# Linear attention in a four-layer kernel on eight cores: square sums by column groups, the query factor cancelled, off-diagonal decays by products, half of the last inverse level

## What was changed

Four things change. (1) The squares of k and q were summed by eight matmuls with one column each, with the squares as weights. Now a weight tile of ones, 32 columns wide, sums them with the squares as moving data, 256 wide, in four matmuls that each write another quarter of the partitions; ScalarE copies the rows out and two transposes turn them into columns. (2) The query's norm isn't multiplied in any more: it enters only as an addend under the root of the output norm, so that its factors, their squares and the last multiplication go. The sign moves into the last subtraction. (3) The block of decays below the diagonal is the product of a column of the first scan and a row of cumulated products, made once in the front and broadcast by the DMA as a third row; GpSimd multiplies. The second scan becomes the second half of the first. (4) The last level of the inverse computes the right half of its columns only; GpSimd copies the left half.

```diff
-        sp.wait_ge(self.s["kept"], 1)
+        sp.wait_ge(self.s["cumulated"], 2)
         for tt in range(self.NT):
-            sp.dma_start(self.scratch[tt // 2, :, tt % 2, :], self.turned[tt * 32:tt * 32 + 32, :]).then_inc(self.s_scratch, 16)
-        sp.wait_ge(self.s_scratch, 16 * self.NT)
+            sp.dma_start(self.scratch[tt // 2, :, tt % 2, :], self.rows[tt * 32:tt * 32 + 32, 0, :]).then_inc(self.s_scratch, 16)
+        for tt in range(1, self.NT, 2):
+            sp.dma_start(self.scratch[tt // 2, :, 2, :], self.rows[tt * 32:tt * 32 + 32, 1, :]).then_inc(self.s_scratch, 16)
+        sp.wait_ge(self.s_scratch, 16 * (self.NT + self.NT // 2))
...
-        self.nc.scalar.activation(self.turned[:, :], self.bank[:, 1, 0:P], ACT.Copy).then_inc(self.s["kept"], 1)
+        self.nc.scalar.activation(self.rows[:, 0, :], self.bank[:, 1, 0:P], ACT.Copy).then_inc(self.s["kept"], 1)
+
+    def vector_products(self, dve):
+
+        dve.wait_ge(self.s["kept"], 1)
+        self.nc.vector.tensor_tensor_scan(self.rows[:, 1, :], self.rows[:, 0, :], self.c["causal"][:, P:2 * P], 1.0, ALU.mult, ALU.add).then_inc(self.s["cumulated"], 1)
+        dve.wait_ge(self.s["cumulated"], 1)
+        self.nc.vector.memset(self.rows[:, 0, 0:1], 0.0).then_inc(self.s["cumulated"], 1)
...
-                        sp.wait_ge(s["scanned"], i * 4)
+                        sp.wait_ge(s["off_done"], i * 2)
                     sp.dma_start(aspread[:, :, :].rearrange("p (b j) n -> p b (j n)", b=2),
-                                 scratch[0][:, 2 * i:2 * i + 2, :, :].rearrange("b j t n -> b (j t n)").unsqueeze(0).to_broadcast([P, 2, 512])).then_inc(s["spread"], 16)
+                                 scratch[0][:, 2 * i:2 * i + 2, :, :].rearrange("b j t n -> b (j t n)").unsqueeze(0).to_broadcast([P, 2, 768])).then_inc(s["spread"], 16)
...
-            def rnorm(m, which):
-
-                pool.wait_ge(s["norm_done"], m * 2 + which + 1)
+            def rnorm(m):
+
+                pool.wait_ge(s["norm_done"], m + 1)
                 if m:
-                    pool.wait_ge(s["q_fac"], m)
-                o = 4 * which
-                g.tensor_tensor(rr[:, o:o + 4], norm[:, o:o + 4], c["mhalf"][:, 0:4], ALU.pow).then_inc(s["rnorm"], 1)
+                    pool.wait_ge(s["rk_cast"], m)
+                g.tensor_tensor(rr[:, :], norm[:, :], c["mhalf"][:, 0:4], ALU.pow).then_inc(s["rnorm"], 1)
+
+            def off_diagonal(m, b):
+
+                pool.wait_ge(s["scanned"], m * 4 + 2 * b + 2)
+                ks = slice(2 * b, 2 * b + 2)
+                g.tensor_tensor(D[:, ks, 256:384], aspread[:, ks, 256:384], D[:, ks, P - 1:P].to_broadcast([P, 2, P]), ALU.mult).then_inc(s["off_done"], 1)
+
+            def keep_left(n):
+
+                pool.wait_ge(s["t_kept"], n * TURNS + 5)
+                if n:
+
+                    pool.wait_ge(s["c2"], n)
+                g.tensor_copy(halves(flat(TR), 6, 0), halves(flat(T16), 6, 0)).then_inc(s["left_kept"], 1)
...
-                g.tensor_tensor(ogp[:, :], og[:, :], c["mhalf"][:, 0:8], ALU.pow).then_inc(s["gain_pow"], 1)
+                g.tensor_tensor(gain[:, :], og[:, :], c["mhalf"][:, 0:8], ALU.pow).then_inc(s["gain_done"], 1)
...
                 output(scale_rows)
-                ahead(rnorm, 0)
+                ahead(rnorm)
                 later(kqv_low)
                 output(wo_low)
+                ahead(off_diagonal, 0)
                 output(y_low)
+                ahead(off_diagonal, 1)
+                now(keep_left)
                 ahead(m16)
                 now(z_low)
-                ahead(rnorm, 1)
...
-            def norm_of(m, which):
-                act.wait_ge(s["ss_done"], m * 2 + which + 1)
-                a.activation(norm[:, 4 * which:4 * which + 4], bank[:, PB[which], 0:4], ACT.Identity, bias=c["eps6"][:, 0:1]).then_inc(s["norm_done"], 1)
+            def keep_sums(m):
+                act.wait_ge(s["ss_done"], m + 1)
+                a.activation(ssr[:, :], bank[:, PB[K], 0:256], ACT.Copy).then_inc(s["ss_kept"], 1)
+
+            def norms(m):
+
+                act.wait_ge(s["ss_turned"], m + 1)
+                if m:
+                    act.wait_ge(s["rnorm"], m)
+                sums = bank[:, PB[K], 256:512].rearrange("p (t w b r) -> p w t b r", t=2, w=2, b=2)[:, :, :, :, 0]
+                a.activation(norm[:, :].rearrange("p (b t) -> p t b", b=2), sums[:, 0, :, :], ACT.Identity, bias=c["eps6"][:, 0:1]).then_inc(s["norm_done"], 1)
+                if m >= 4:
+                    act.wait_ge(s["gain_in"], m - 3)
+                a.activation(qadd[:, m % 4, :, :, :], sums[:, 1, :, :].unsqueeze(3).to_broadcast([P, 2, 2, 2]), ACT.Identity, scale=128e-6,
+                             bias=c["eps10"][:, 0:1]).then_inc(s["qadd_done"], 1)
...
-                for g in range(2):
-                    ins = a.activation(TR[:, g, :], bank[:, XB[g], :], ACT.Copy)
-                ins.then_inc(s["t_kept"], 1)
+                a.activation(halves(flat(TR), 6, 1), packed(bank[:, XB[0], :], 6), ACT.Copy).then_inc(s["t_kept"], 1)
...
-                ahead(norm_of, 0)
-                ahead(norm_of, 1)
+                ahead(keep_sums)
                 solving(keep_first, 1)
+                ahead(norms)
...
-                v.tensor_tensor_scan(D[:, k, 0:256], aspread[:, k, :], seed[:, k, 0:256], 0.0, ALU.mult, ALU.add)
-                v.tensor_tensor_scan(D[:, k, 256:384], aspread[:, k, P:256], seed[:, k, 256:384], 0.0, ALU.mult, ALU.add).then_inc(s["scanned"], 1)
+                v.tensor_tensor_scan(D[:, k, 0:256], aspread[:, k, 0:256], seed[:, k, :], 0.0, ALU.mult, ALU.add).then_inc(s["scanned"], 1)
...
+                dve.wait_ge(s["off_done"], m * 2 + b + 1)
                 if b == 0:
-                    dve.wait_ge(s["scanned"], m * 4 + 4)
...
-                v.tensor_tensor(og[:, :], oss[:, :], f2[:, h % 2, :], ALU.mult).then_inc(s["gain_step"], 1)
-                dve.wait_ge(s["gain_step"], h + 1)
-                v.tensor_scalar(og[:, :], og[:, :], 1.0 / 128, 1e-6, ALU.mult, ALU.add).then_inc(s["gain_in"], 1)
-
-            def gain_of(h):
-                dve.wait_ge(s["gain_pow"], h + 1)
-                v.tensor_tensor(gain[:, :], ogp[:, :], factors(h), ALU.mult).then_inc(s["gain_done"], 1)
-
-            def q_factor(h):
-
-                dve.wait_ge(s["rnorm"], h * 2 + 2)
-                if h >= 2:
-                    dve.wait_ge(s["gain_done"], h - 1)
-                q = rr[:, 4:8].rearrange("p (b t) -> p t b", b=2)
-                for j in range(2):
-                    ins = v.tensor_scalar(fq[:, h % 2, :, :, j], q, -(128.0 ** -0.5), None, ALU.mult)
-                ins.then_inc(s["q_step"], 1)
-                dve.wait_ge(s["q_step"], h + 1)
-                v.tensor_tensor(f2[:, h % 2, :], factors(h), factors(h), ALU.mult).then_inc(s["q_fac"], 1)
+                dve.wait_ge(s["qadd_done"], h + 1)
+                if h:
+                    dve.wait_ge(s["gain_done"], h)
+                v.scalar_tensor_tensor(og[:, :], oss[:, :], 1.0 / 128, qadd[:, h % 4, :, :, :].rearrange("p t b j -> p (t b j)"), ALU.mult, ALU.add).then_inc(s["gain_in"], 1)
...
-                v.tensor_tensor(xs, bank[:, 6 + b, :].rearrange("p (t e) -> p t e", t=2), xs, ALU.add).then_inc(s["added"], 1)
+                v.tensor_tensor(xs, xs, bank[:, 6 + b, :].rearrange("p (t e) -> p t e", t=2), ALU.subtract).then_inc(s["added"], 1)
...
+                    dve.wait_ge(s["left_kept"], n)
...
+                        decays.vector_products(dve)
...
                 solving(solved, 1)
+                ahead(scan, 2)
                 output(gated, 0)
                 output(gated, 1)
-                ahead(scan, 2)
+                ahead(scan, 3)
...
-            def sums(m, which):
-
-                pe.wait_ge(s["sq_done"], m * 2 + which + 1)
-                pe.wait_ge(s["conv_done"], m * 4 + K + which + 1)
-                for tt in range(4):
-                    last = t.matmul(bank[:, PB[which], tt:tt + 1], sq[:, which, tt * P:tt * P + P], c["one"][:, 0:1], start=True, stop=True)
+            def sums(m):
+
+                pe.wait_ge(s["sq_done"], m * 2 + 2)
+                pe.wait_ge(s["conv_done"], m * 4 + K + 1)
+                if m == 0:
+                    pe.wait_ge(s["ones"], 1)
+                for which in range(2):
+                    for b in range(2):
+                        o = 32 * (2 * which + b)
+                        last = t.matmul(bank[o:o + 32, PB[K], 0:256], ones[:, :], sq[:, which, b * 256:b * 256 + 256], start=True, stop=True)
                 last.then_inc(s["ss_done"], 1)
 
+            def turn_sums(m):
+
+                pe.wait_ge(s["ss_kept"], m + 1)
+                for tt in range(2):
+                    last = t.transpose(bank[:, PB[K], 256 + tt * P:256 + tt * P + P], ssr[:, tt * P:tt * P + P], c["ident"][:, :])
+                last.then_inc(s["ss_turned"], 1)
+
             def rk_cast(m):
 
```

(69 more changed lines are left out.)

29 lines of the change are left out of this document (11 added, 18 removed).

## The computation

```python
qkv_conv = silu(causal_depthwise_conv(x @ W_qkv.T, conv_w))     # 4 taps
q, k, v = split(qkv_conv)                                        # 16 heads of q and k, 32 of v, width 128
_l2norm = lambda x: x * rsqrt(sum(x * x) + 1e-6)
q, k = _l2norm(q) / sqrt(128), _l2norm(k)
g, beta = -exp(A_log) * softplus(a + dt_bias), sigmoid(b)
def step(state, xs):                                             # over 256 positions
    state = state * exp(g_t)
    delta = (v_t - state @ k_t) * beta_t
    state = state + outer(k_t, delta)
    return state, state @ q_t
y = norm_w * o * rsqrt(mean(o * o) + 1e-6) * silu(z)
out = y @ W_out.T
```

## The kernel as it stood

| | us |
|---|---|
| time, median of 3 runs (lowest, highest) | 791.28 (790.29, 791.49) |
| the profiled execution, its slowest core (core 4) | 792.3 |
| spans of the eight cores in it | 780.0 to 792.3 |
| TensorE matmuls busy | 700.9 (88%) |
| TensorE weight loads busy (they overlap the matmuls) | 603.9 (76%) |
| VectorE busy | 590.4 (75%) |
| ScalarE busy | 441.8 (56%) |
| GpSimd busy | 368.0 (46%) |

### Its profile

The page is one execution under the profiler, slowest core; times in us unless marked ns, Lnnn a source line. Parts: engine busy times, 40 slices in busy tenths (PEclk is TensorE's granted clock), DMA queues, the critical chain, the costliest instruction groups (busy, mean ns, idle before and its releaser), DMA issues. The chain is left out here.

```text
span 792.3 us, 16027 instructions; the slowest of 8 cores (780.0 to 792.3 us)
## 1 busy us (share of the span) xinstructions
PE 700.9 (88%) x6177; PEld 603.9 (76%) x6177; DVE 590.4 (75%) x1100; ACT 441.8 (56%) x994; POOL 368.0 (46%) x362
## 2 busy tenths in 40 slices
PE   6995956589899999999999999999999988749996
PEld 4763845468788888888888888888888877737885
DVE  2683465587898998989989899898998953345554
ACT  2443426155776766676666767676576745315441
POOL 1332422234275574664745647556464453235540
PEclk9997976567999999999999999999999979968998
DMA  8700003214225044040340311302101000640000
GB/s 251 223 1 1 1 0 39 45 41 68 19 63 82 9 74 58 25 81 10 73 82 1 82 35 48 81 2 82 59 23 55 15 14 14 100 73 1 2 1 27
DMA packets 23259, 38.89 MB, mean 49 GB/s; under 512 B 4816, under 2 KB 11024, under 8 KB 22416
## 3 DMA queue, kind: packets, MB, share of 16 engines
q1 hardware_dynamic: 23184, 37.86, 22.6%
HBM read 37.26 MB, written 0.59 MB: 48 GB/s over the span
## 5 line engine op out<-in xcount | busy, mean ns | idle before, releaser
L1323 DVE SCALAR_TENSOR_TENSOR conv_out<-delta_banks,taps_head,conv_out 128x510 f32<-128x510 f32 (+2 forms) x192 | 139.4, 739 | 5.1 <-ACT conv_out L1138 3.1
L1400 DVE TENSOR_TENSOR y<-delta_banks,c_level 128x512 f16<-128x512 f32 x112 | 77.4, 691 | 29.7 <-PE delta_banks L1622 28.1
L1346 DVE TENSOR_TENSOR delta_matrices<-delta_banks,decay 128x768 f32<-128x768 f32 x64 | 58.3, 952 | 23.7 <-PE delta_banks L1571 22.4
L1054 POOL TENSOR_TENSOR y_cols_low<-XT,y_cols_high 128x1024 fp32r<-128x1024 f32 x14 | 33.1, 2367 | 80.1 <-ACT y_cols_high L1164 80.1
L1138 ACT ACTIVATE conv_out<-delta_banks,taps_head 128x512 f32<-128x512 f32 x64 | 43.6, 684 | 38.3 <-PE delta_banks L1532 38.3
L1229 ACT ACTIVATE x<-delta_banks 128x512 f16<-128x512 f32 x80 | 47.6, 595 | 30.4 <-PE delta_banks L1640 30.3
L1331 DVE TENSOR_TENSOR_SCAN decay<-decays_spread,decay_seeds 128x256 f32<-128x256 f32 x64 | 58.1, 908 | 4.4 <-DMA decays_spread<-decay_scratch 4.4
L1532 PE MATMUL delta_banks<-XT_high,w_kqv_high 128*128 128x512 f32 x128 | 57.1, 446 | 2.1 <-POOL w_kqv_low L1027 2.1
L1639 PEld LDWEIGHTS delta_banks<-y,t 128*128 128x128 f16 x640 | 45.6, 104 | 16.1 <-issue 9.7
L1639 PE MATMUL delta_banks<-y,t 128*128 128x64 f16 x640 | 52.8, 199 | 3.0 <-DVE y L1400 2.6
L1234 ACT ACTIVATE t<-delta_banks 128x512 f16<-128x512 f32 x80 | 48.1, 601 | 10.8 <-PE delta_banks L1640 10.8
(11 more groups left out here) (221 smaller groups left out, 2253.7 us busy)
## 6 DMA issues: line engine op xcount, KB each, us to landing
w_kqv_head<-in_w_in SPq DMA_DIRECT2D x16, 512.0 KB, 9.9
decays_spread<-decay_scratch SPq DMA_DIRECT2D x16, 512.0 KB, 8.5
w_z_head<-in_w_in SPq DMA_DIRECT2D x16, 256.0 KB, 4.4
w_out_head<-in_w_out SPq DMA_DIRECT2D x16, 256.0 KB, 7.2
up_words<-in_pg SPq DMA_DIRECT2D x1, 1024.0 KB, 9.7
up_words<-in_pu SPq DMA_DIRECT2D x1, 1024.0 KB, 12.7
up_words<-in_pd SPq DMA_DIRECT2D x1, 1024.0 KB, 15.2
delta_matrices<-in_sg SPq DMA_DIRECT2D x8, 128.0 KB, 5.8
```

The lines of the kernel that those rows point to most:

```text
L1323: v.scalar_tensor_tensor(acc[:, :, lag:256], raw[:, :, 0:256 - lag], cw[:, m % 2, ct, 3 - lag:4 - lag], acc[:, :, lag:256], ALU.mult, ALU. ...
L1346: v.tensor_tensor(MP2[:, m % 3, 2 * b:2 * b + 2, part, :], bank[:, PB[K + part], 0:384].unsqueeze(1).to_broadcast([P, 2, 384]), D[:, 2 * b ...
L1400: v.tensor_tensor(Y16[:, lv, :, :].rearrange("p g (b two s) -> p g b two s", two=2, s=1 << lv)[:, :, :, 0, :], bank[:, YB, :].rearrange("p ...
```

## Measured

The edit saved 2.5% of the run time.

The changed kernel takes 772.12 us (median of 4 runs, 769.59 to 774.75) against 791.38 us before (median of 4 too); the ratio is 0.9752, with a 95% interval of 0.9717 to 0.9787. The profiled executions are 770.5 us now (core 5) and 792.3 us before (core 4).

The account below looks back on a forecast made before the run. The prediction took TensorE's queue to bound the linear attention: 1.2 to 1.3 us saved a head over 15 heads, about 19 us. 791.3 - 19 + 3 (front) - 0.5 (drain) gave about 775 us, range 767 to 785.

Parts of the forecast that it names:

- TensorE's own queue sets the time, so terms count as they shorten it.: Linear attention: TensorE, busy 73.21 of 75 us, sets the time; a change counts as far as it shortens TensorE's queue.
- VectorE off the path: Linear attention: losing four scans of 0.40 us and five tiny factor operations a head on VectorE only thins short waits.
- The square sums save 1.0 us a head.: Linear attention: replacing eight one-column matmuls, about 1.7 us a head, by four on column groups and two transposes saves 1.0 us.
- The last level saves 0.2 us a head.: Last inverse level: eight matmuls go from 128 wide (0.61 us) to 64 wide (0.40 us), saving 0.2 us a head.
- The front loses 3 us.: Front: the spread decays' transfer, half larger and starting later, lands 4 us later; less 1.5 us of scans, about 3 us lost.
- The other side: TensorE waits 1.8 us a head for the longer norm chain.: Keys' norm, decays and inverse's left half: if TensorE waits 1.8 us more a head, 802 us; chance of slower 0.06.
- The drain returns 0.5 us.: Drain: the shorter gain chain returns about 0.5 us.

## Afterwards

### Why the prediction was right, and which of its steps were wrong

Forecast were 775 us, 767 to 785, faster; measured were 772 us. The number was right, most of the way to it was not, and that the two met was luck.

**The main cause.** Two things that have little to do with TensorE's amount of work account for nearly all of the 2.5%. With the square sums streaming 64 columns in place of one, and nothing else changed, the kernel before came to 0.9885 of its time: the stretches at half clock inside the steps went, and every step took 32.1 us. With VectorE's narrow scans (four a step, 0.40 us each) left out as well, so that a part of the result isn't computed, and TensorE's, ScalarE's and GpSimd's work otherwise untouched, it came to 0.9774 (0.9727 to 0.9821) and the step to 31.3 us. The whole change gives 0.9752 (0.9717 to 0.9787) and 31.1 us. So VectorE's relief, with TensorE's work left whole, gives 0.8 of the 1.0 us a step. Moving a hold-up without taking work away gave nothing: with GpSimd's 2.4 us subtraction placed where VectorE's first scan no longer meets it, the step stayed at 32.1 us, as the second scan then met GpSimd's next subtraction and took 1.60 us. What a step with no hold-up at all would take is open.

**"TensorE's own queue sets the time, so terms count as they shorten it."** This was the wrong step. TensorE was busy for 73.21 us of 75, but at the end of VectorE's chain in each undisturbed step it waited 0.67 us for the solved rows, and VectorE, at 69.21 us of 75, had run for 19 us ahead of that point with no pause over 0.2 us. TensorE's own work did shrink, by 1.5 us of busy time a step, a little more than the forecast's 1.2 to 1.3, but its idle time grew from 0.85 to 1.36 us a step. That its busy time fell doesn't tell what shortened the step; the run that left its work whole does. The prediction called VectorE off the path and its relief a thinning of short waits. With the four narrow scans put back alone into the changed kernel, the step grew from 31.1 to 33.1 us and the kernel became slower than the original, at a ratio of 1.0109; that is more than their own 1.6 us, since one of them was also held up by a GpSimd instruction for 2.1 us. TensorE's queue was the next limit close behind: without the narrow scans in the kernel before it was busy for 98.4% of the time.

**"The square sums save 1.0 us a head."** The mechanism was right: four groups of 32 columns run side by side, and eight passes of 256 columns took 0.64 us with the tail, where two batches of one-column sums had taken 1.7 us. The Trainium skill, page "TensorE: Matmul & The Clock Gate", Part 3, says that tiles on distinct column groups run at the same time; the trace agrees. But the saving didn't reach the step: the sums and the matmuls after them up to the gate took 3.14 us before and 3.33 us after, because the old batches had covered VectorE's and ScalarE's way to the rounded values. TensorE now waits 0.68 us there and 0.33 us for the copied sums, and comes to the solved rows 19.98 us into the step, where it had been ready for them at 20.03 us before. With the old sums put back alone into the changed kernel that section took 2.91 us. The step nevertheless grew from 31.1 to 31.7 us. VectorE's first scan then came behind GpSimd's subtraction for the next head's weights and took 2.45 us in place of 0.68 us, and TensorE waited 0.31 us for the solved rows again. That this hold-up is what made the 0.6 us is read from the timelines; no run isolates it.

**"The last level saves 0.2 us a head."** It saved 0.06 us by the starts, and with the whole level put back alone the step stayed at 31.1 to 31.2 us and the time was 769.65 us on another chip, no longer than the changed kernel's. The forecast took the difference of the durations, 0.61 less 0.40 us, where the distance to the next start counts: 0.60 us before and 0.54 us after.

**Not foreseen: the clock.** The page before already showed it: five steps of core 4 took 33.3 to 33.6 us in place of 32.1, each with a stretch at half clock (1.2 GHz) of some 3.4 us that began about 1 us behind the one-column sums. TensorE counted as busy there and ahead of it. Over the cores that is 3 to 5 steps at about 1.35 us each, 4 to 7 us. With 64 columns in place of one the stretches were gone; put back into the changed kernel, the one-column sums brought one to three a core.

**"The front loses 3 us."** It lost about 1.2 us, the cores' mean of the first step's start, which scatters by 5 us from core to core. The spread's landing grew from 8.5 to 9.1 us (medians of the pages) although it carries half as much again; the forecast let it grow with its bytes, by some 4 us with the later start.

**"The other side: TensorE waits 1.8 us a head for the longer norm chain."** It waits 0.33 us for the copied sums, and its transposes of the keys' norm show no wait on GpSimd.

**"The drain returns 0.5 us."** From the start of the last step to the next layer the cores' mean fell by 3.9 us, from 68.1 to 64.3 us. Some of it is that four cores before and one after had 13.7 us at half clock there, which cost those cores up to 6 us. No run isolates this, and with eight cores and one execution each it may in part be chance.

The sum came out because the errors cancelled: about 19 us were booked for TensorE's queue, and about 13 us came through the shorter step, of which VectorE's relief alone gives some 10, and 4 to 7 us from the clock. The front and the end together were booked as a loss of 2.5 us and were a gain of some 2.7 us in the cores' mean.

### What to carry to other kernels

A busy share near 98% doesn't prove that an engine sets the pace: look in one step of the loop for the last wait that recurs, here 0.67 us behind a neighbour at 92%, and follow that neighbour's chain. Work saved ahead of such a wait can turn into waiting, as that of the square sums did here. Read the clock in narrow stretches, since a few matmuls with one column can cost a half-clock stretch behind them; filling them up to 64 columns lengthened no step here. Before work is moved between VectorE and GpSimd, lay their two timelines side by side and look which instructions with two SBUF operands meet.

### What the hardware showed that was not expected

In these traces, VectorE instructions with two SBUF operands and GpSimd's subtraction of two SBUF operands held one another up for the length of the instruction, with one exception. A scan of 0.67 us took 1.55 us before the change and 2.45 us with the old sums in the changed kernel, an added scan of 0.39 us took 2.53 us, and a 128x8 product of 0.17 us took 2.20 us, each ending with the subtraction or up to 0.6 us behind it. VectorE's filter instructions, which take one operand from PSUM, kept 0.74 us beside it. The Trainium skill, page "SBUF — State Buffer", section "Who interferes with whom", states an exclusive lock of that kind, which goes to whoever comes first; the traces agree, down to the case where the scan starts 0.06 us ahead and the subtraction takes 2.79 us in place of 2.37 us. The exception: with a small memset put ahead of the first scan in the changed kernel, a scan that followed 0.21 us behind the subtraction's recorded start took 0.63 us, and it was the subtraction that took 3.02 us; why is open.

The clock fell although TensorE counted as busy. The Trainium skill, page "TensorE: Matmul & The Clock Gate", Part 1, has a gate that follows how busy the engine has been; by the traces the one-column matmuls, busy by the record, didn't keep it open in three to five steps a core, and the same matmuls with 64 columns did in all.
